# First layer of a two-layer kernel: another order of VectorE's work, h's shift added by TensorE, norms three pairs ahead, rounds written out

**Trace summary.** The page is one execution under the profiler, slowest core; times in us unless marked ns, Lnnn a source line. Parts: engine busy times, 40 slices in busy tenths (PEclk is TensorE's granted clock), DMA queues, the critical chain, the costliest instruction groups (busy, mean ns, idle before and its releaser), DMA issues. The chain is left out here.

```text
span 3253.7 us, 92585 instructions
## 1 busy us (share of the span) xinstructions
PE 2822.5 (87%) x37874; PEld 2483.9 (76%) x37874; DVE 2396.6 (74%) x5212; ACT 1458.7 (45%) x3128; POOL 785.0 (24%) x888
## 2 busy tenths in 40 slices
PE   4777777389999999999999999999999985888876
PEld 2444544289999999999999999999999985778622
DVE  4999999577677677767767767776776644777499
ACT  2554544234443544444444445445434533555354
POOL 2444444101111112111111111211111111222176
PEclk7989889699999999999999999999999998999899
DMA  1000000300000000000000000000000002111133
GB/s 57 25 27 28 24 27 27 75 3 7 7 12 7 7 12 8 7 7 12 7 7 12 8 7 9 11 7 7 12 8 7 9 6 90 39 39 39 37 100 89
DMA packets 104352, 75.38 MB, mean 23 GB/s; under 512 B 8384, under 2 KB 101312, under 8 KB 103872
## 3 DMA queue, kind: packets, MB, share of 16 engines
q1 hardware_dynamic: 104000, 70.19, 7.5%
HBM read 48.21 MB, written 21.95 MB: 22 GB/s over the span
## 5 line engine op out<-in xcount | busy, mean ns | idle before, releaser
L1246 DVE TENSOR_TENSOR l_v<-l_ring,l_ks 64x512 f32<-64x512 f32 x1024 | 706.0, 689 | 452.8 <-PE l_ring L1108 439.0
L1028 ACT ACTIVATE l_qa<-l_ring 64x512 f32<-64x512 f32 x1024 | 638.2, 623 | 617.6 <-PE l_ring L1108 608.5
L1106 PE MATMUL l_ring<-l_hT_hi,l_w_hi 128*128 128x256 f32 x3072 | 897.1, 292 | 16.2 <-DVE l_qa L1260 8.4
L1108 PE MATMUL l_ring<-l_hT_hi,l_w_lo 128*128 128x256 f32 x3072 | 860.1, 280 | 0.3 <-issue 0.3
L1107 PE MATMUL l_ring<-l_hT_lo,l_w_hi 128*128 128x256 f32 x3072 | 860.1, 280 | 0.0
L1106 PEld LDWEIGHTS l_ring<-l_hT_hi,l_w_hi 128*128 128x128 f32 x3072 | 578.3, 188 | 54.8 <-DVE l_qa L1260 19.8
L998 POOL TENSOR_TENSOR l_qa<-l_qa,l_rden 128x384 f32<-128x384 f32 (+1 forms) x320 | 279.4, 885 | 1324.4 <-DVE l_rden L1258 936.5
L1108 PEld LDWEIGHTS l_ring<-l_hT_hi,l_w_lo 128*128 128x128 f32 x3072 | 579.5, 189 | 0.5 <-issue 0.5
L1107 PEld LDWEIGHTS l_ring<-l_hT_lo,l_w_hi 128*128 128x128 f32 x3072 | 579.8, 189 | 0.0
L1151 PE MATMUL l_o_ps<-l_qa,l_wo 64*128 64x128 f32 x8192 | 492.9, 272 | 1.9 <-DVE l_qa L1260 1.9
L1151 PEld LDWEIGHTS l_o_ps<-l_qa,l_wo 64*128 64x128 f32 x8192 | 469.0, 186 | 18.5 <-issue 2.0
(11 more groups left out here) (214 smaller groups left out, 3477.8 us busy)
## 6 DMA issues: line engine op xcount, KB each, us to landing
l_staged<-L_wqkv SPq DMA_DIRECT2D x32, 192.0 KB, 2.3
l_x<-x SPq DMA_DIRECT2D x64, 64.0 KB
x<-l_y SPq DMA_DIRECT2D x64, 64.0 KB
l_h<-x SPq DMA_DIRECT2D x64, 64.0 KB
l_xres<-x SPq DMA_DIRECT2D x64, 64.0 KB
l_wo<-L_wo SPq DMA_DIRECT2D x2, 2048.0 KB, 17.4
x<-l_xres SPq DMA_DIRECT2D x64, 64.0 KB
fa_x<-x SPq DMA_DIRECT2D x64, 64.0 KB
```

The source lines that it names most:

```text
L1028: last = act.activation(qa[half(ab), :, heads_of(u, par), :].rearrange("p t c s -> p c t s"), ps, ACT.Relu, scale=SCALE)
L1106: pe.matmul(ps[:, c], w_hi[:, cols], hi, start=True, stop=False)
L1108: last = pe.matmul(ps[:, c], w_lo[:, cols], hi, start=False, stop=True)
L1246: last = dve.tensor_tensor(v[half(ab), :, heads_of(u, par), :].rearrange("p t c s -> p c t s"), ps, scale, ALU.mult)
```

**Starting point.**

- median of 3 runs: 3254.18 us
- the profiled execution's own time: 3256.56 us
- its span: 3253.7 us
- VectorE busy over the span: 2396.6 us (74%)
- TensorE busy over the span: 2822.5 us (87%)
- VectorE, TensorE, ScalarE, GpSimd busy from 100 to 560 us: 440.82, 338.82, 235.25, 206.58 us of 460

**Task.**

```python
h = _layernorm(x, axis=-1) * (1 + ca) + sa
x = x + ga * _L0_attn_ref(h, ...)      # projections, rotation, relu, running sums of k*v, q times sums, divide, @ wo
h = _layernorm(x, axis=-1) * (1 + cb) + sb
x = x + gb * _L0_ffn_ref(h, ...)       # the kernel computes the layer norm of h, with gain and bias
```

```python
# inside _L0_attn_ref
Q = jax.nn.relu(q)
K = jax.nn.relu(k)
kv_state = jnp.einsum('blhd,blhm->blhdm', K, v)
kv_cumsum = jnp.cumsum(kv_state, axis=1)
k_cumsum = jnp.cumsum(K, axis=1)
numerator = jnp.einsum('blhd,blhdm->blhm', Q, kv_cumsum)
denominator = jnp.einsum('blhd,blhd->blh', Q, k_cumsum)[..., None]
out = numerator / (denominator + EPS)
```

**Modification.**

- x is loaded four pairs ahead into a ring of 5 (before: three, ring of 4), and norm 0 runs three pairs ahead instead of two.
- VectorE's order within a round is new; norm 2 is finished one round later, and `biased` has two buffers.
- h is only multiplied by its scale on VectorE. Its shift comes in TensorE: the transposes become matmuls with the identity, and a second matmul adds the transposed shift tile to the same PSUM.
- The rounds of all engines are written out instead of looped, and semaphores count from zero.

```diff
-    RING = 4
-    AHEAD = 3
+    RING = 5
+    AHEAD = 4
...
-        x1, biased, y = sb("l0_x1", [P, 2, D]), sb("l0_biased", [P, 2, D]), sb("l0_y", [P, 2, 2, D])
+        x1, biased, y = sb("l0_x1", [P, 2, D]), sb("l0_biased", [P, 2, 2, D]), sb("l0_y", [P, 2, 2, D])
...
             @block.tensor
                 def turn(n):
                     h_done.wait(pe, n + 1)
                     hT_done.wait(pe, n)
                     for t in range(2):
-                        last = pe.transpose(hT_ps[:, t, 0:P], h[:, t, :], ident_sb[:, :])
+                        pe.matmul(hT_ps[:, t, 0:P], h[:, t, :], ident_sb[:, :], start=True, stop=False)
+                        last = pe.matmul(hT_ps[:, t, 0:P], consts[:, M0_SHIFT, :], ident_sb[:, :], start=False, stop=True)
...
-                for n in range(2):
-                    turn(n)
-                    project(n)
-
-                def body(i, b):
-                    n = i * RING + b
-                    sums(n, 0, b % 2)
-                    if in_range(i, b - 1, RING):
-                        attended(n - 1)
-                        output(n - 1)
-                    sums(n, 1, b % 2)
-                    if in_range(i, b + 2, RING):
+                for n in range(-2, PAIRS):
+                    if exists(n):
+                        sums(n, 1)
+                    if exists(n + 2):
                         turn(n + 2)
                         project(n + 2)
-
-                all_rounds(pe, RING, body)
-                attended(PAIRS - 1)
-                output(PAIRS - 1)
+                    if exists(n + 1):
+                        sums(n + 1, 0)
+                    if exists(n):
+                        attended(n)
+                        output(n)
...
             @block.vector
+                def prepare(n):
+                    scaled_done[0].wait(dve, n + 1)
+                    hT_ps_done.wait(dve, n)
+                    h_done.mark(dve.tensor_tensor(h[:, :, :], scaled[:, 0], mod(M0_SCALE), ALU.mult))
...
+                for n in range(-3, PAIRS + 2):
+                    if exists(n):
+                        product(n, 0)
+                    if exists(n + 3):
+                        inputs.wait_x(dve, n + 3)
+                        measured0 = measure(0, n + 3, inputs.x(n + 3))
+                    if exists(n + 1):
+                        turned_at = turn(n + 1)
+                    if exists(n + 3):
+                        mean(0, measured0)
+                    if exists(n + 1):
+                        rotate(n + 1, turned_at)
+                    if exists(n - 1):
+                        residual(n - 1)
+                    if exists(n + 3):
+                        invert(0, n + 3)
+                    if exists(n - 1):
+                        x1_done.wait(dve, n)
+                        mean(1, measure(1, n - 1, x1))
+                    if exists(n):
+                        reduce(n, 0)
+                    if exists(n - 1):
+                        invert(1, n - 1)
+                    if exists(n):
+                        product(n, 1)
+                        reduce(n, 1)
+                    if exists(n + 3):
+                        prepare(n + 3)
+                    if exists(n - 1):
+                        scaled_done[1].wait(dve, n)
+                        steps.wait(steps.mark(dve.tensor_tensor(scaled[:, 1], scaled[:, 1], mod(M0_SCALE2), ALU.mult)))
+                        scaled_done[2].wait(dve, n - 1)
+                        normed_at = steps.mark(dve.tensor_tensor(normed[:, :, :], scaled[:, 1], mod(M0_SHIFT2), ALU.add))
+                    if exists(n - 2):
+                        scaled_done[2].wait(dve, n - 1)
+                        gained_at = steps.mark(dve.tensor_tensor(scaled[:, 2], scaled[:, 2], mod(M0_GAIN2), ALU.mult))
+                    if exists(n - 1):
+                        steps.wait(normed_at)
+                        measured2 = measure(2, n - 1, normed)
+                    if exists(n - 2):
+                        steps.wait(gained_at)
+                        biased_done.wait(dve, n - 1)
+                        y_stored[n % 2].wait(dve, 32 * ((n - 2) // 2))
+                        y_done.mark(dve.tensor_tensor(y[:, n % 2], scaled[:, 2], biased[:, n % 2], ALU.add))
+                    if exists(n - 1):
+                        mean(2, measured2)
+                    if exists(n):
+                        attended(n)
+                    if exists(n - 1):
+                        invert(2, n - 1)
```

More of the change, by code:

```diff
@@ L281, in __init__, with load_x, wait_x, x @@
         self.x_in = [Signal(scope, f"l0_x_in{k}") for k in range(self.RING)]
-    def load_x(self, sp, n, slot):
+    def load_x(self, sp, n):
+        slot = n % self.RING
         for t in range(2):
             self.x_in[slot].mark(sp.dma_start(self.xin[:, slot, t, :], self.x_t[n * 2 + t]), 16)
+    def wait_x(self, engine, n):
+        self.x_in[n % self.RING].wait(engine, 32 * (n // self.RING) + 32)
+    def x(self, n):
+        return self.xin[:, n % self.RING]
     def start(self, sp):
         for n in range(self.AHEAD):
-            self.load_x(sp, n, n)
+            self.load_x(sp, n)
         for dst, src in self.constants:
@@ L337, in layer0 @@
         staged_in, hi_done, lo_done = Signal(s, "l0_staged_in"), Signal(s, "l0_hi_done"), Signal(s, "l0_lo_done")
-        y_stored = [Signal(s, f"l0_y_stored{k}", 32) for k in range(2)]
+        y_stored = [Signal(s, f"l0_y_stored{k}") for k in range(2)]
         dve_steps = s.sem("l0_dve_steps")
@@ L363, in sums_of, with exists @@
             return cum_ps[:, heads, 0:V0 * D0]
+        def exists(n):
+            return 0 <= n < PAIRS
         with nc.Block() as block:
@@ L369, in _ @@
                 sp.dma_start(consts[:, :, :], mods[0:7].rearrange("m p d -> p m d")).then_inc(loaded, 16)
[L370 to L376, removed]
-                def body(i, b):
-                    n = i * RING + b
-                    if in_range(i, b + 3, RING):
-                        x1_done.wait(sp, n)
-                        inputs.load_x(sp, n + 3, (b + 3) % RING)
-                    lo_done.wait(sp, n)
-                    staged_in.mark(sp.dma_start(staged[:, :], next_w[:, bass.ds(n * PART, PART)]), 16)
-                    if in_range(i, b - 1, RING):
-                        store(n - 1, (b - 1) % 2)
-                all_rounds(sp, RING, body)
-                store(PAIRS - 1, (PAIRS - 1) % 2)
+                for n in range(PAIRS + 2):
+                    if exists(n) and n + AHEAD_X < PAIRS:
+                        x1_done.wait(sp, n)
+                        inputs.load_x(sp, n + AHEAD_X)
+                    if exists(n):
+                        lo_done.wait(sp, n)
+                        staged_in.mark(sp.dma_start(staged[:, :], next_w[:, n * PART:n * PART + PART]), 16)
+                    if exists(n - 2):
+                        y_done.wait(sp, n - 1)
+                        for t in range(2):
+                            y_stored[n % 2].mark(sp.dma_start(out_t[(n - 2) * 2 + t], y[:, n % 2, t, :]), 16)
                 for k in range(2):
@@ L408, in rotate @@
                         straight[:, :, :].rearrange("p t (g d) -> p t g d", d=D0),
-                        raw[:, par].rearrange("p t (g d) -> p t g d", d=D0),
-                        cos_sb[:, bass.ds(n * 2, 2), :].unsqueeze(2).to_broadcast([P, 2, 2 * H0, D0]), ALU.mult))
-                def multiply(n, par, tiles=range(2)):
+                        raw[:, n % 2].rearrange("p t (g d) -> p t g d", d=D0),
+                        cos_sb[:, n * 2:n * 2 + 2, :].unsqueeze(2).to_broadcast([P, 2, 2 * H0, D0]), ALU.mult))
@@ L413, in multiply @@
+                def multiply(n):
                     qk_done.wait(pool, n + 1)
                     cum_ps_done.wait(pool, 4 * (n - 1))
-                    for t in tiles:
-                        k = qk[:, par, t, D:2 * D].rearrange("p (h d) -> p h d", d=D0)
+                    for t in range(2):
+                        k = qk[:, n % 2, t, D:2 * D].rearrange("p (h d) -> p h d", d=D0)
                         kv_done.mark(pool.tensor_tensor(
-                            kv[:, par, t], k.unsqueeze(2).to_broadcast([P, H0, V0, D0]),
-                            v1[:, par, t].unsqueeze(3).to_broadcast([P, H0, V0, D0]), ALU.mult))
+                            kv[:, n % 2, t], k.unsqueeze(2).to_broadcast([P, H0, V0, D0]),
+                            v1[:, n % 2, t].unsqueeze(3).to_broadcast([P, H0, V0, D0]), ALU.mult))
@@ L441, in _, with rest @@
-                all_rounds(pool, RING, body)
-                bias(PAIRS - 1)
+                        biased[:, n % 2], x1[:, :, :], consts[:, M0_BIAS2, :].unsqueeze(1).to_broadcast([P, 2, D]), ALU.add))
+                def rest(n):
+                    hi_done.wait(pool, n + 1)
+                    part = slice(n * PART, n * PART + PART)
```

(182 more changed lines are left out.)

135 lines of the change are left out of this document (26 added, 109 removed).

**Predicted.** VectorE was taken to bound the first layer, at 17.23 us a pair. Removed stalls and shift, less new holds, gave 16.2 to 17.2 us; over some 30 pairs, 3254 - 30 = 3224 us, range 3146 to 3256.

**Outcome.** Change in run time: -1.7%.

The changed kernel takes 3201.92 us (median of 4 runs, 3196.38 to 3204.44) against 3254.3 us before (median of 4): 52.4 us less, a ratio of 0.9832 with a 95% interval of 0.982 to 0.9844. The profiled execution's span went from 3253.7 to 3201.0 us.

The account below looks back on a forecast made before the run.

Parts of the forecast that it names:

- VectorE bounds the first layer, and h's two operations lose about 3.2 us a pair to GpSimd.: First layer: VectorE busy 440.8 of 460 us; two 128x256 operations took 1.76 and 2.28 us under GpSimd's products, not 0.425.
- operations that read PSUM under GpSimd's products: VectorE's first-layer order: PSUM readers, statistics and the reduction go under GpSimd's two products, which removes 3.2 us a pair.
- The move of h's shift to TensorE saves 0.45 us a pair, and its matmuls cost nothing.: First layer: removes 0.45 us more from VectorE, adding two short matmuls to TensorE, which waits 4 us for h.
- Norm 0's small product comes about 0.1 us behind the start of the products and is held 2.2 us, norm 1's 0.7, norm 2's up to 1.: VectorE: norm 0's due about 1.7 us, GpSimd begins 1.57; norm 1's loses to GpSimd's bias, norm 2's to the weights' remainder.
- The sum: a pair of 16.2 to 17.2 us, and likeliest 30 us less for the kernel.: First layer: 0.1 to 1 us less a pair over some 30 pairs, from 3254 to 3224 us.
- Free of stalls a pair takes 13.5 us.: First layer: a pair without any stalls would take some 13.5 us, 110 us less in all.
- about 3150: Whole kernel: if the norms' tiny products aren't held by GpSimd, it ends near 3150 us.
- Filling and draining are unchanged.: Start and end of the first layer's pairs: assumed unchanged, so the gain comes only from some 30 pairs.

**Why the prediction was right, and where its sizes were off.**

**The main cause.** VectorE sets the pace of the first layer, and before the change two of its 128x256 operations, which make h and read two operands from SBUF, stood under GpSimd's two `kv` products. They took 1.76 and 2.28 us in a pair of tiles where such an operation otherwise takes 0.42. The change puts norm 1's statistics, an inverse and a reduction there instead, and none of them was stretched. Making h fell from 4.00 to 0.34 us of the round, counted from start to start. With h's operation alone moved back under the products, it took 1.45 us and the kernel 3231.6 us instead of 3201.9. The earlier norm 0, the larger ring for x and the second buffer of `biased` weren't undone by themselves; what they add (the new order may need them) is not shown.

**Where the gain is smaller than that.** The change also moved the norms' small products (two numbers per partition, two SBUF operands) under GpSimd's work, where they took 2.03, 0.67 and 0.79 us instead of 0.16: 3.0 us a pair given back. Written as operations that read one tensor and a per-partition factor, with nothing else changed, they took 0.33 us for two (two stand for one before) and the kernel 3127.9 us. So the new holds cost some 74 us at least, more than the whole change gained.

The Trainium skill's page "SBUF — State Buffer", section "Who interferes with whom", says that a VectorE instruction with two SBUF inputs contends with a GpSimd instruction that reads SBUF, that the shared port pair is an exclusive lock which whoever issues first keeps for the whole instruction, and that `tensor_reduce` never contends on trn2. The trace agrees: 2.03 us for two numbers per partition under `kv`, and 1.32 us for the reduction at the same place, as elsewhere. That GpSimd can be the one to wait shows too: `biased` took 0.90 us where it began beside h's operation (before, and with h's operation moved back), 0.73 us in the changed kernel.

Step by step:

- *VectorE bounds the first layer, and h's two operations lose about 3.2 us a pair to GpSimd.* Right: making h became 3.66 us shorter from start to start, of which 0.45 us is the removed operation. The forecast also counted on operations that read PSUM under GpSimd's products; in the changed kernel's trace none stood there.
- *The move of h's shift to TensorE saves 0.45 us a pair, and its matmuls cost nothing.* Right: with the shift put back on VectorE the pair took 0.46 us more and the kernel 3216.5 us, 14.6 more. TensorE's wait for h before the change was 3.6 us rather than 4.
- *Norm 0's small product comes about 0.1 us behind the start of the products and is held 2.2 us, norm 1's 0.7, norm 2's up to 1.* Right in kind and near in size: 1.9, 0.5 and 0.6 us beyond the usual 0.16, 3.0 in all. In the trace GpSimd starts at 304.84 and the small product at 305.00 us. That 0.16 us isn't the point, though: with norm 0's product put ahead of the residual's operations, norm 1's took 1.91 us in its stead, and the kernel only got to 3192.6 us.
- *The sum: a pair of 16.2 to 17.2 us, and likeliest 30 us less for the kernel.* The terms don't add up to that: 13.5 + 2.2 + 0.7 and 0 to 1 us more are 16.4 to 17.4 us. And 30 us is the upper end of the stated 0.1 to 1 us a pair, over 30 pairs. The measured pair of 15.68 us lies below both ranges.
- *Free of stalls a pair takes 13.5 us.* This is the term that was mis-sized, and the main reason why the gain was 52.4 us and not 30. It is 15.68 - 3.0 = 12.7 us; with the small products in the form that isn't held the kernel took 3127.9 us, where the forecast had about 3150. Two things were left out of it. The sine product no longer waits for `straight`, GpSimd's raw times cosine (0.92 to 0.59 us from start to start). And independent operations now stand beside each other: an operation that waits for the one before it starts 0.45 us behind it, one that doesn't 0.34. At four 128x256 operations of the pair that is 0.51 us; norm 2's statistics, which the operation for the output y now follows, give 0.25 us; and some 0.2 us is lost again, mostly at norm 1's statistics and one query product.
- *Filling and draining are unchanged.* Not quite: the third pair's rotation came at 68.34 instead of 74.31 us, about 6 us sooner; the round before it alone took 10.68 instead of 17.01 us. The 29 rounds from there to the last rotation gave 50.7 us (503.4 to 452.7 us).
- *The rounds written out* had no price in the forecast. They are no gain by themselves: the kernel before, with only its rounds written out, took 3267.1 us against 3255.6. GpSimd's `w_lo` then starts 0.11 us ahead of the VectorE operation that makes the first layer's output y, and holds it 0.74 us in most pairs, of which the sine product gives 0.33 back. In the changed kernel y stands elsewhere and isn't held (0.41 us).

By the traces the second layer begins 56.4 us sooner (558.59 against 614.98 us) and the end comes 52.7 us sooner. The 3.7 us between aren't explained; the changed kernel's runs differ by 8 us among themselves.

**What to carry to other kernels.**

When VectorE and GpSimd both work in a stage, list for each GpSimd operation which VectorE instructions fall under it, and count how many SBUF tensors each reads: what counts is what it reads and not how long it is, and an operation on two numbers per partition lost 1.9 us here. Avoiding one hold by order shifted the rest of the list into the next one here (9.3 us gained of 74); changing the form, to one tensor and a per-partition scalar, removed it, and products with an operand in PSUM weren't held. And an order that depends on 0.1 us between two engines was turned here by writing out the loops alone, so look at the medians of such pairs after each change.

**What the runs showed of the hardware.**

- Here a held instruction got through at the end of one GpSimd instruction, even where the next followed at once: norm 0's small product ran from 305.00 to 307.03 us, and the boundary of the two back-to-back `kv` lies at about 306.99 us (4.30 us for both).
- Under GpSimd's `kv` products these were not stretched: reciprocals (0.15 us), statistics (0.47), reductions (1.32), tensor-scalar operations on one element per partition (0.33 for two), and products with one operand in PSUM (1.41 for two, seen where the small products had the tensor-scalar form).
- TensorE's granted clock rose from 0.90 to 1.00, though its busy share hardly did (73 to 76%). The rows (microseconds of PE, PEld, DVE, ACT, POOL, granted clock) of three pairs before and three after:

```profile
300.82:352.59 51.77, 37.83 (x134) 25.43 (x133) 49.80 (x114) 26.72 (x63) 23.54 (x15) 0.90 0.09 27
```

```profile
303.44:350.47 47.03, 35.51 (x152) 25.10 (x151) 45.73 (x111) 25.78 (x65) 21.62 (x15) 1.00 0.10 30
```

Before, TensorE stood idle for 3.57 us waiting for h, and the projection behind it took 2.72 us. In the changed kernel h is there in time, and the projection takes 1.56 us. The two lines before, then the one after:

```profile
307.22 0.44 PE L559 MATMUL l_turn_ps<-l_ident,l_h 128*128 128x128 f32 x2 [3.57 <-DVE l_h L651]
308.12 2.72 PE L566 MATMUL l_proj_ps<-l_wqkv,l_hT 128*128 128x384 f32 x4 [0.46 <-ACT l_hT L465]
```

```profile
308.48 1.56 PE L529 MATMUL l_proj_ps<-l_wqkv,l_hT 128*128 128x384 f32 x4 [0.93 <-ACT l_hT L450]
```

At a granted clock of 1.00, the higher of the two levels (2.4 GHz), the work and the two added matmuls fit in less busy time than before. It didn't set this kernel's time, as VectorE was busy 45.73 of these 47.03 us.
